# Experts' last step by tiles, relative attention's small arrays and first raw weight loaded during the experts, first rows scaled on VectorE

## The chip, the cores and the metric

The kernel runs on the 8 cores of one Trainium2 chip. Each core computes its own share of the rows without exchanging data with the others. The metric is the device time in microseconds of the slowest core.

## The reference

Four residual layers follow one another: a linear attention, an attention with experts, an attention over the batch with relative positions, and the attention with experts again (C = 256, 8 experts, 8 heads of 128 in the relative attention). The part that matters:

```python
def _layernorm(x, axis=-1, eps=1e-05):
    m = jnp.mean(x, axis=axis, keepdims=True)
    v = jnp.var(x, axis=axis, keepdims=True)
    return (x - m) / jnp.sqrt(v + eps)
...
def _L0_attn_b_ref(x, gamma, beta, Wq, Wv, Wr, u_bias, v_bias, Wout, bout):
    ...
    h = (x - mu) * jax.lax.rsqrt(var + 1e-05) * gamma + beta
    pe = _sinusoid_pe(I, D, x.dtype)[::-1]
    q = (h @ Wq).reshape(I, B, H, F)
    k = (h @ Wq).reshape(I, B, H, F)
    v = (h @ Wv).reshape(I, B, H, F)
    r = (pe @ Wr).reshape(I, H, F)
    content = jnp.einsum('ibnf,jbnf->ijbn', q + u_bias, k)
    pos = jnp.einsum('ibnf,jnf->ijbn', q + v_bias, r)
    pos = _left_shift(pos)
    attn = jax.nn.softmax((content + pos) / sqrt_d, axis=1)
    o = jnp.einsum('ijbn,jbnf->ibnf', attn, v).reshape(I, B, H * F)
    return o @ Wout + bout

def _L0_ffn_ref(src, ...):
    ...
    x = _rmsnorm(src + sa, norm1_w)
    flat = x.reshape(S, C)
    shared = _swiglu(flat @ W_shared_in) @ W_shared_out
    ...
    h = _swiglu(flat @ W1_shared)
    for e in range(E):
        routed = routed + h @ W2_experts[e] * w[:, e:e + 1]
    out = x + (shared + routed).reshape(Bb, Tt, C)
    return _rmsnorm(out, norm2_w)

x = x + _L0_attn_a_ref(_layernorm(x), ...)
x = x + _L0_ffn_ref(_layernorm(x), ...)
x = x + _L0_attn_b_ref(_layernorm(x), ...)
x = x + _L0_ffn_ref(_layernorm(x), ...)
```

## The kernel before

Each layer is a phase with its own buffers and semaphores, and a phase ends with a barrier of all engines. The expert phase (prefix `fe`) takes the sorted token rows in 11 steps of 3 tiles of 128 rows: TensorE makes hidden values and expert outputs, VectorE accumulates, ScalarE sums the squares, GpSimd raises to the power -0.5, adds the residual, and scatters each tile to DRAM by an indirect DMA. The sum of step s is finished during step s+1; after the last step it is finished by itself, three tiles at a time. The relative attention (prefix `ra`) then reads these rows back in 4 groups of 4x128 rows: VectorE measures them, ScalarE normalizes, GpSimd applies gamma and beta, TensorE turns them, and ScalarE and VectorE split them into high and low halves ahead of the query matmuls. Its weights are loaded by SyncE at the start of the phase, in program order, gamma, beta, the identity, the mask and the output bias on one semaphore (`weights_in`), the five arrays for the positions on another (`prep_in`). Raw weights of 1 MB pass through two buffers and are split by a ScalarE copy and a VectorE subtraction.

Of the kernel before, what the change touches and what calls it, by code (L numbers as in the profile page):

```python
# [8 lines left out]
ALU = mybir.AluOpType  # L9
# [7 lines left out]
P = 128  # L17
C = 256
# [1999 lines left out]

def ffn_sorted(nc, sorted_d, out_d, w, res, offsets):

# [7 lines left out]
    with Phase(nc, "fe") as ph:  # L2028
# [19 lines left out]
        ss_ready, ms_ready, rms_ready = sem("ss_ready"), sem("ms_ready"), sem("rms_ready")  # L2048
        out_chain, out_added, idx_ready = sem("out_chain"), sem("out_added"), sem("idx_ready")
        block = ph.ctx.enter_context(nc.Block())  # L2050

# [5 lines left out]
        @block.sync  # L2057
        def _(sp):
            def load(s):
                if s >= SLOTS:  # L2060

                    sp.wait_ge(out_done[s % SLOTS], s // SLOTS * S * 16)
                sp.dma_start(row[:, s % SLOTS], sorted_d[s * W:(s + 1) * W].rearrange("(k p) c -> p k c", p=P)).then_inc(rows_in[s % SLOTS], 16)

            load(0)
            for dst, a in ((ident, w["ident"]), (n2w, w["n2w"].broadcast_to([P, C]))):
                sp.dma_start(dst[:], a).then_inc(weights_in, 16)
            for s in range(1, STEPS):
                load(s)
            for i, s in enumerate(out_done):  # L2070
                sp.wait_ge(s, (STEPS - i + SLOTS - 1) // SLOTS * S * 16)

        @block.gpsimd
        def _(pool):
# [11 lines left out]
            def finish(s):  # L2086
# [6 lines left out]
                for k in range(S):  # L2093
                    nc.gpsimd.indirect_dma_start(out_d, bass.IndirectOffsetOnAxis(ap=idx[:, s % SLOTS, k:k + 1], axis=0),
                                                 row[:, s % SLOTS, k, C:2 * C], None).then_inc(out_done[s % SLOTS], 16)

            def step(s, first, last):
                if not first:
                    pool.wait_ge(ms_ready, s)
                    nc.gpsimd.tensor_tensor(rms[:, :], ms[:, :], nhalf[:, :], ALU.pow).then_inc(rms_ready, 1)  # L2100
                if not last:
                    for n in range(NP):
                        hidden_lo(s, n)
                        if n == 4 and not first:
                            finish(s - 1)
                    places(s)
                else:
                    finish(s - 1)

# [35 lines left out]
        def _(dve):  # L2145
# [31 lines left out]
            def output(s):  # L2177
                dve.wait_ge(rms_ready, s + 1)
                for k in range(S):
                    nc.vector.scalar_tensor_tensor(out=acc[:, k], in0=acc[:, k], scalar=rms[:, k:k + 1], in1=n2w[:, :],  # L2180
                                                   op0=ALU.mult, op1=ALU.mult).then_inc(out_chain, 1)

            def step(s, first, last):
                link = None if first else Chain(dve, ex_chain, s - 1, EXC)
                for k in range(S):
                    if not first:
                        accumulate(link, k, s - 1)
                    if k == 0 and not last:
                        dve.wait_ge(xh_ready, s + 1)
                        nc.vector.tensor_tensor(xl[:, :, :], tp[:, :, 0:W], xh[:, :, :].bitcast(F32), ALU.subtract).then_inc(xl_ready, 1)  # L2190
                if not first:
                    dve.wait_ge(ss_ready, s * S)
                    nc.vector.tensor_scalar(ms[:, :], ss[:, :], 1.0 / C, RMS_EPS, ALU.mult, ALU.add).then_inc(ms_ready, 1)
                if last:
                    output(s - 1)
                    return
                for n in range(NP):
                    pair(s, n, first)
                    if n == 2 and not first:
                        output(s - 1)  # L2200
                    if n == 6:
                        if not first:

                            dve.wait_ge(out_added, s)
                        nc.vector.tensor_copy(acc[:, :, :], row[:, s % SLOTS, :, 0:C]).then_inc(acc_set, 1)
# [549 lines left out]

def relative_attention(nc, x_d, out_d, w):

# [8 lines left out]
    with Phase(nc, "ra") as ph:  # L2766
# [6 lines left out]
        h1, h = sb("h1", [P, B, C]), sb("h", [P, B, C])  # L2773
        ident, gamma, beta, bout = sb("ident", [P, P]), sb("gamma", [P, C]), sb("beta", [P, C]), sb("bout", [P, C])
        wq_hi, wq_lo = sb("wq_hi", [P, CH, FW], F32R), sb("wq_lo", [P, CH, FW], F32R)
        wv_hi, wv_lo = sb("wv_hi", [P, CH, FW], F32R), sb("wv_lo", [P, CH, FW], F32R)
        wo_hi, wo_lo = sb("wo_hi", [P, H, C], F32R), sb("wo_lo", [P, H, C], F32R)
        raw = [sb(f"raw{n}", [P, 2 * FW]) for n in range(2)]
        wr, wqt = sb("wr", [P, CH, FW]), sb("wqt", [P, H, C])

        w9, w9_hi, w9_lo = sb("w9", [P, CH, E * H]), sb("w9_hi", [P, CH, E * H], F32R), sb("w9_lo", [P, CH, E * H], F32R)
        pos_t, r9, ub, vb = sb("pos_t", [P, CH, E - 1]), sb("r9", [P, H, E]), sb("ub", [P, H]), sb("vb", [P, H])
        vr, ones, vrow = sb("vr", [P, H, E - 1]), sb("ones", [P, P]), sb("vrow", [P, B, H])
        vrow2 = sb("vrow2", [P, 2 * B * H])
        tril = sb("tril", [P, NJ, H])
        hT_hi, hT_lo = sb("hT_hi", [P, NT, CH, G], F32R), sb("hT_lo", [P, NT, CH, G], F32R)
# [11 lines left out]

        weights_in, prep_in, consts = sem("weights_in"), sem("prep_in"), sem("consts")
        raw_in = [sem("raw_in0"), sem("raw_in1")]  # L2800
# [11 lines left out]
        SOFT, AT_POS, AT_EXP = 11, 6, 8  # L2812
        NW = 5
        NPREP = 5

# [30 lines left out]
        def _(sp):  # L2846
# [11 lines left out]
            load(0)  # L2858
            for dst, a in ((wr, w["b_wr"]), (pos_t, w["pos_t"]), (ub, w["u_t"]), (vb, w["v_t"]), (wqt, w["b_wqt"])):
                sp.dma_start(dst[:], a).then_inc(prep_in, 16)  # L2860
            load_raw(0)
            for dst, a in ((gamma, w["gamma"].broadcast_to([P, C])), (beta, w["beta"].broadcast_to([P, C])), (ident, w["ident"]),
                           (tril, w["tril"]), (bout, w["bout"].broadcast_to([P, C]))):
                sp.dma_start(dst[:], a).then_inc(weights_in, 16)
            load_raw(1)
# [28 lines left out]
        def _(pool):  # L2894
# [13 lines left out]
            def scale(j):  # L2908

                pool.wait_ge(normalized, (j + 1) * K4)  # L2910
                if j == 0:
                    pool.wait_ge(weights_in, NW * 16)
                if j:
                    pool.wait_ge(turned, j)
                for n, (par, op) in enumerate(((gamma, ALU.mult), (beta, ALU.add))):
# [12 lines left out]
            def step(j, b, known):  # L2928
# [4 lines left out]

                if b == (0 if j == -2 else 3) and known(j + 2):
                    scale(j + 2)
# [4 lines left out]
        def _(act):  # L2940
            def high(n):
                act.wait_ge(raw_in[n % 2], (n // 2 + 1) * 16)
                nc.scalar.copy(flat(raws[n][1][:, :, :]), raw[n % 2][:, :]).then_inc(split_hi, 1)
# [42 lines left out]
            def step(j, b, known):  # L2986
# [7 lines left out]
                if b == 1:  # L2994
                    if known(j - 2):
                        turned_result(j - 2)
                    if j == 0:

                        act.wait_ge(prep, 5)
                        nc.scalar.copy(w9_hi[:, :, :], w9[:, :, :]).then_inc(split_hi, 1)  # L3000
                if b == 2:
                    if j == -2:
                        high(0)
                    if known(j):
# [12 lines left out]
        def _(dve):  # L3017
            def measure_rows(j):
# [11 lines left out]
                nc.vector.tensor_scalar(var[:, :], mv[:, :, 1], 1.0 + LN_EPS, LN_EPS * LN_EPS, ALU.mult, ALU.add).then_inc(var_ready, 1)  # L3030
                nc.vector.tensor_scalar(nmean[:, :], mv[:, :, 0], -1.0, None, ALU.mult).then_inc(var_ready, 1)

            def low(n):
# [66 lines left out]
            def position_rows():  # L3100

                dve.wait_ge(prep_in, NPREP * 16)
                dve.wait_ge(prep_pe, 1)
# [18 lines left out]
            def step(j, b, known):  # L3122
# [3 lines left out]
                if b == 0:  # L3126
                    if known(j - 1):
                        dot(j - 1, 3)
                        soften(j - 1)
                    if j == -2:  # L3130
                        position_rows()
                elif known(j):
                    dot(j, b - 1)
                if b == 1:
                    if j == 0:
                        dve.wait_ge(weights_in, NW * 16)
                        dve.wait_ge(consts, 2)
# [22 lines left out]
        def _(pe):  # L3160
            pe.wait_ge(prep_in, NPREP * 16)
            for n in range(H):
# [5 lines left out]
            def turn(j):  # L3168

                pe.wait_ge(h_ready, 2 * (j + 1))  # L3170
                if j == 0:
                    pe.wait_ge(weights_in, NW * 16)
                else:
                    pe.wait_ge(hT_lo_ready, j)
# [75 lines left out]
            def position_columns():  # L3250
                pe.wait_ge(prep, 3)
                pe.wait_ge(consts, 2)
                nc.tensor.matmul(last_ps[:, 0:H * (E - 1)], ones[:, :], vr[:, :, :].rearrange("p h e -> p (h e)"), start=True,
# [37 lines left out]
def transformer(nc, x_d, out_d, w):  # L3291
# [14 lines left out]
    with expert_weights(nc, "f1") as parts, nc.sbuf_tensor("expert_columns", [1, SORTED // P], I32) as offsets:  # L3306
        ffn_attend(nc, "f1", qk_d, v_d, heads_d, w, parts, N // T * 8, T, ready)
        first.close()
        ffn_sort(nc, xa_d, src_d, heads_d, sorted_d, w, offsets)
        ffn_sorted(nc, sorted_d, xb_d, w, parts, offsets)  # L3310
    relative_attention(nc, xb_d[0:N], xc_d, w)
    ffn_project(nc, "f2", xc_d, src_d, qk_d, v_d, w, T, T // 2)
# [88 lines left out]
```

## Time and profile before

| what | value |
|---|---|
| time, 3 runs | 2263.9, 2263.47, 2261.19 us; median 2263.47 us |
| profiled execution, its own time | 2255.14 us |
| its span (slowest core; cores 2236.5 to 2253.3) | 2253.3 us |
| granted TensorE clock, mean of the slowest core | 0.922 |
| PE busy | 1943.8 us (86%) |
| DVE busy | 1528.4 us (68%) |
| ACT busy | 1020.3 us (45%) |
| POOL busy | 808.2 us (36%) |

PE is TensorE, PEld its weight load, DVE VectorE, ACT ScalarE, POOL GpSimd, SPq the DMA queue of SyncE. The times in the trace are microseconds from the start of the span. The busy shares are averages over all phases; the border between the experts and the relative attention lies at about 1619 to 1663 us, and there the shares are others: between 1631.80 and 1663.10 us PE was busy for 8.96 of 31.30 us.

### The profile page before, as it was taken

Reading aid. Unit: us, or ns where it says so; the run is one execution under the profiler, and the core shown is the slowest. Engines: PE = TensorE matmul, PEld = TensorE weight load, DVE = VectorE, ACT = ScalarE, POOL = GpSimd, SP = SyncE. Lnnn points to the kernel's source line nnn. Section 1 sums busy time; section 2 is a strip of 40 time slices with the busy share of each in tenths; the row PEclk is TensorE's granted clock in tenths of the full one; section 3 lists DMA queues with packets and bytes.
Section 4 is the critical chain, followed back from the end, with each engine's and each line's share of the span. In section 5 each row is a group of like instructions: output and inputs, shape, how many; then the busy total and the mean of one; then the engine's idle time right before and its main releaser. Section 6 shows DMA issues by size and latency. Waiting matters only on the chain. (4 is left out here: it accounts for less than half of the span.)

```text
span 2253.3 us, 33843 instructions; the slowest of 8 cores (2236.5 to 2253.3 us)
## 1 busy us (share of the span) xinstructions
PE 1943.8 (86%) x12162; PEld 1215.7 (54%) x12162; DVE 1528.4 (68%) x3217; ACT 1020.3 (45%) x1526; POOL 808.2 (36%) x943
## 2 busy tenths in 40 slices
PE   5899879999999999995829999999759999538878
PEld 5788732233233333324619898888647777412256
DVE  5787789999999999972834444454337776446543
ACT  3354537778777777774512222122132221116720
POOL 4357864232311212101442334242345542155310
PEclk9999979999999999997759999999869999758979
DMA  4013642222211211105340101000040000343110
GB/s 126 1 64 117 191 131 80 77 64 81 70 35 60 56 39 57 35 16 178 126 152 1 44 22 43 22 27 25 14 132 24 27 19 10 89 122 104 54 40 10
DMA packets 117598, 145.73 MB, mean 65 GB/s; under 512 B 23352, under 2 KB 92216, under 8 KB 116794
## 3 DMA queue, kind: packets, MB, share of 16 engines
q1 hardware_dynamic: 93190, 105.99, 15.0%
q0 software_dynamic: 23168, 36.53, 5.6%
q8 instruction: 99, 1.62, 0.3%
q10 hardware_dynamic: 1076, 1.06, 0.1%
q14 instruction: 65, 0.53, 0.1%
HBM read 94.15 MB, written 49.03 MB: 64 GB/s over the span
## 5 line engine op out<-in xcount | busy, mean ns | idle before, releaser
L1378 ACT ACTIVATE f_fa_probs<-f_fa_score 128x1024 f32<-128x1024 f32 x576 | 562.1, 1023 | 207.6 <-PE f_fa_score L1526 204.9
L1423 DVE TENSOR_REDUCE f_ready_pm<-f_fa_ring 128x1 f32<-128x512 f32 x980 | 611.1, 683 | 21.2 <-PE f_fa_ring L1499 16.8
L1541 PE MATMUL f_fa_acc<-f_fa_probs,f_fa_va 128*32 128x512 f32 (+1 forms) x2112 | 257.2, 559 | 2.5 <-ACT f_fa_probs L1378 1.5
L1526 PE MATMUL f_fa_score<-f_fa_qs,f_fa_ks 64*128 64x512 bf16 (+1 forms) x1408 | 197.8, 384 | 16.0 <-issue 8.8
L1499 PE MATMUL f_fa_ring<-f_fa_ks,f_fa_qs 64*128 64x512 bf16 x704 | 179.0, 395 | 28.6 <-DMA f_fa_qs<-ffn_qk 20.2
L1499 PEld LDWEIGHTS f_fa_ring<-f_fa_ks,f_fa_qs 64*128 64x128 bf16 x704 | 51.0, 93 | 219.6 <-DVE f_ready_pm L1423 127.5
L1280 POOL CAST f_fa_pair<-f_fa_mx 128x16 bf16<-128x16 f32 (+1 forms) x38 | 7.3, 193 | 377.1 <-DVE f_fa_mx L1431 377.1
L2080 POOL TENSOR_TENSOR fe_hl<-fe_v,fe_hh 128x384 fp32r<-128x384 f32 x88 | 88.8, 1016 | 102.6 <-ACT fe_hh L2119 102.4
L2161 DVE SCALAR_TENSOR_TENSOR fe_acc<-fe_ex,fe_row,fe_acc 128x256 f32<-128x256 f32 x132 | 63.9, 484 | 87.4 <-PE fe_ex L2236 84.1
L1526 PE MATMUL f_fa_score<-f_ready_qs,f_ready_ks 64*128 64x512 bf16 (+1 forms) x896 | 122.4, 384 | 0.3
L1526 PEld LDWEIGHTS f_fa_score<-f_fa_qs,f_fa_ks 64*128 64x128 bf16 (+1 forms) x1408 | 70.1, 96 | 78.8 <-issue 23.3
L1423 DVE TENSOR_REDUCE f_fa_pm<-f_fa_ring 128x1 f32<-128x512 f32 x128 | 80.4, 683 | 42.8 <-PE f_fa_ring L1499 42.0
L2926 POOL TENSOR_TENSOR ra_prod<-ra_q 128x1024 f32<-128x1024 f32 x32 | 73.0, 2281 | 100.8 <-ACT ra_q L2967 100.2
L1499 PE MATMUL f_fa_ring<-f_ready_ks,f_ready_qs 64*128 64x512 bf16 x404 | 99.7, 391 | 9.3 <-PEq L59 4.1
L2236 PE MATMUL fe_ex<-f_w_hi,fe_hh 128*128 x264 | 105.0, 398 | 0.2 <-DVE fe_acc L2161 0.2
L2236 PE MATMUL fe_ex<-f_w_lo,fe_hh 128*128 x264 | 102.9, 390 | 0.0
L2236 PE MATMUL fe_ex<-f_w_hi,fe_hl 128*128 x264 | 102.9, 390 | 0.0
L2170 DVE SCALAR_TENSOR_TENSOR fe_th<-fe_th,fe_hp 128x384 f32<-128x384 f32 x88 | 48.5, 552 | 72.3 <-ACT fe_th L2137 72.3
L2137 ACT ACTIVATE fe_th<-fe_hp 128x384 f32<-128x384 f32 x88 | 43.3, 493 | 116.1 <-PE fe_hp L2259 116.1
L1499 PEld LDWEIGHTS f_fa_ring<-f_ready_ks,f_ready_qs 64*128 64x128 bf16 x404 | 29.7, 94 | 121.3 <-DVE f_ready_pm L1423 90.0
L2132 ACT ACTIVATE fe_sq<-fe_acc 128x256 f32<-128x256 f32 x33 | 13.8, 419 | 175.2 <-DVE fe_acc L2157 175.2
L1541 PEld LDWEIGHTS f_fa_acc<-f_fa_probs,f_fa_va 128*32 128x32 f32 x2112 | 42.0, 108 | 85.7 <-issue 55.2
(477 smaller groups left out, 4769.2 us busy)
## 6 DMA issues: line engine op xcount, KB each, us to landing
ffn_qk<-fr_parts SPq DMA_DIRECT2D x96, 128.0 KB, 2.3
f_fa_raw<-w POOLq DMA_DIRECT2D x20, 512.0 KB, 5.2
fe_row<-sorted_rows SPq DMA_DIRECT2D x11, 780.0 KB, 4.4
f_fa_ks<-ffn_qk SPq DMA_DIRECT2D x52, 128.0 KB
f_fa_qs<-ffn_qk SPq DMA_DIRECT2D x72, 64.0 KB
fr_x<-x SPq DMA_DIRECT2D x8, 512.0 KB, 5.8
after_linear<-fr_x SPq DMA_DIRECT2D x8, 512.0 KB, 3.3
ffn_src<-fr_src SPq DMA_DIRECT2D x8, 512.0 KB, 3.2
```

The costliest lines, as they stand in the source:

```text
L1378: nc.scalar.activation(probs[n % 4][:, :, :], score[n % 2][:, :, :], ACT.Exp, scale=SCALE).then_inc(exp_done, 1)
L1423: nc.vector.tensor_reduce(pm[:, j % 2, j // 4, j // 2 % 2:j // 2 % 2 + 1], bank(x)[:, :], AX.X, ALU.max).then_inc(ring_read, 1)
L1499: nc.tensor.matmul(bank(x)[:, :], qs[u % NB][rows, 0, p * P:(p + 1) * P], ks[u % NB][rows, 0, half * G:(half + 1) * G], start=True, stop=T ...
L1526: mm = nc.tensor.matmul(score[n % 2][:, h], ks[u % NB][rows, part, k * P:(k + 1) * P], qs[u % NB][rows, part, queries], start=part == 0, s ...
L1541: mm = nc.tensor.matmul(acc[32 * s:32 * s + 32, :], va[u % NB][:, k, h, :], probs[n % 4][:, h, at:at + HQ], start=k == 0, stop=k == KT - 1)
L2080: nc.gpsimd.tensor_tensor(hl[:, n], v[:, n % 2], hh[:, n].bitcast(F32), ALU.subtract).then_inc(hl_ready, 1)
L2132: nc.scalar.activation(sq[:, :], acc[:, k], ACT.Square, accum_out=ss[:, k:k + 1]).then_inc(ss_ready, 1)
L2137: nc.scalar.activation(th[:, n % 2], hp[n % 2][:, 0, 0:W], ACT.Tanh, scale=0.5).then_inc(tanh_ready, 1)
L2161: link(nc.vector.scalar_tensor_tensor(out=acc[:, k], in0=bank[:, j * C:(j + 1) * C], scalar=row[:, s % SLOTS, k, e:e + 1], in1=acc[:, k], ...
L2170: link(nc.vector.scalar_tensor_tensor(out=th[:, n % 2], in0=th[:, n % 2], scalar=1.0, in1=bank[:, 0, 0:W], op0=ALU.add, op1=ALU.mult))
L2236: mm = nc.tensor.matmul(out, a[:, c, t], r, start=kc == 0 and j == 0, stop=kc == HID // P - 1 and j == 2)
L2926: nc.gpsimd.tensor_tensor(prod[k][:, :], q[:, j % 2, 0], q[:, j % 2, k], ALU.mult).then_inc(prod_ready, 1)
```

## The change

Three things are changed around the border of the two phases. In the experts' last step VectorE and GpSimd finish each tile alone (mean, power, scaling, residual, scatter) as soon as its accumulation is done, where before all three tiles went together. Nine small arrays of the relative attention and the raw query weight (1 MB) get buffers that are allocated ahead of the expert phase, and SyncE loads them during it, after the rows of step 3; the transposed query weight stays in the relative phase, now right behind the first rows, and the value weight follows it. VectorE, not GpSimd, applies gamma and beta to the first 4x128 rows, and ScalarE copies the high half of the query weight as its first work of the phase.

```diff
@@ -2067,6 +2068,10 @@
                 sp.dma_start(dst[:], a).then_inc(weights_in, 16)
             for s in range(1, STEPS):
                 load(s)
+                if s == SLOTS:
+                    for dst, a in following:
+                        sp.dma_start(dst, a).then_inc(following_in, 16)
+            sp.wait_ge(following_in, len(following) * 16)
             for i, s in enumerate(out_done):
                 sp.wait_ge(s, (STEPS - i + SLOTS - 1) // SLOTS * S * 16)
 
@@ -2094,7 +2099,23 @@
                     nc.gpsimd.indirect_dma_start(out_d, bass.IndirectOffsetOnAxis(ap=idx[:, s % SLOTS, k:k + 1], axis=0),
                                                  row[:, s % SLOTS, k, C:2 * C], None).then_inc(out_done[s % SLOTS], 16)
 
+            def finish_tile(s, k):
+
+                pool.wait_ge(ms_ready, s + k + 1)
+                nc.gpsimd.tensor_tensor(rms[:, k:k + 1], ms[:, k:k + 1], nhalf[:, k:k + 1], ALU.pow).then_inc(rms_ready, 1)
+                pool.wait_ge(out_chain, s * S + k + 1)
+                residual = row[:, s % SLOTS, k, C:2 * C]
+                nc.gpsimd.tensor_tensor(residual, residual, acc[:, k], ALU.add).then_inc(out_added, 1)
+                pool.wait_ge(out_added, s + k + 1)
+                pool.wait_ge(idx_ready, s + 1)
+                nc.gpsimd.indirect_dma_start(out_d, bass.IndirectOffsetOnAxis(ap=idx[:, s % SLOTS, k:k + 1], axis=0),
+                                             residual, None).then_inc(out_done[s % SLOTS], 16)
+
             def step(s, first, last):
+                if last:
+                    for k in range(S):
+                        finish_tile(s - 1, k)
+                    return
                 if not first:
                     pool.wait_ge(ms_ready, s)
                     nc.gpsimd.tensor_tensor(rms[:, :], ms[:, :], nhalf[:, :], ALU.pow).then_inc(rms_ready, 1)
@@ -2104,8 +2125,6 @@
                         if n == 4 and not first:
                             finish(s - 1)
                     places(s)
-                else:
-                    finish(s - 1)
 
             steps(step)
 
@@ -2180,20 +2199,30 @@
                     nc.vector.scalar_tensor_tensor(out=acc[:, k], in0=acc[:, k], scalar=rms[:, k:k + 1], in1=n2w[:, :],
                                                    op0=ALU.mult, op1=ALU.mult).then_inc(out_chain, 1)
 
+            def output_tile(s, k):
+                dve.wait_ge(ss_ready, s * S + k + 1)
+                nc.vector.tensor_scalar(ms[:, k:k + 1], ss[:, k:k + 1], 1.0 / C, RMS_EPS, ALU.mult, ALU.add).then_inc(ms_ready, 1)
+                dve.wait_ge(rms_ready, s + k + 1)
+                nc.vector.scalar_tensor_tensor(out=acc[:, k], in0=acc[:, k], scalar=rms[:, k:k + 1], in1=n2w[:, :],
+                                               op0=ALU.mult, op1=ALU.mult).then_inc(out_chain, 1)
+
             def step(s, first, last):
                 link = None if first else Chain(dve, ex_chain, s - 1, EXC)
                 for k in range(S):
                     if not first:
                         accumulate(link, k, s - 1)
+                    if last:
+                        if k == 0:
+                            dve.wait_ge(rms_ready, s - 1)
+                        output_tile(s - 1, k)
                     if k == 0 and not last:
                         dve.wait_ge(xh_ready, s + 1)
                         nc.vector.tensor_tensor(xl[:, :, :], tp[:, :, 0:W], xh[:, :, :].bitcast(F32), ALU.subtract).then_inc(xl_ready, 1)
+                if last:
+                    return
                 if not first:
                     dve.wait_ge(ss_ready, s * S)
                     nc.vector.tensor_scalar(ms[:, :], ss[:, :], 1.0 / C, RMS_EPS, ALU.mult, ALU.add).then_inc(ms_ready, 1)
-                if last:
-                    output(s - 1)
-                    return
                 for n in range(NP):
                     pair(s, n, first)
                     if n == 2 and not first:
@@ -2753,7 +2782,27 @@
 
 
 
-def relative_attention(nc, x_d, out_d, w):
+def relative_arrays(nc, ctx):
+
+    def sb(name, shape):
+        return ctx.enter_context(nc.sbuf_tensor(f"ready_{name}", shape, F32, side="right"))
+
+    H, FE = 8, 128
+    return {"ident": sb("ident", [P, P]), "gamma": sb("gamma", [P, C]), "beta": sb("beta", [P, C]), "bout": sb("bout", [P, C]),
+            "tril": sb("tril", [P, T // P, H]), "wr": sb("wr", [P, CH, H * FE]), "pos_t": sb("pos_t", [P, CH, 8]),
+            "ub": sb("ub", [P, H]), "vb": sb("vb", [P, H]), "raw0": sb("raw0", [P, 2 * H * FE])}
+
+
+def relative_loads(ready, w):
+
+    for name, a in (("wr", w["b_wr"]), ("pos_t", w["pos_t"]), ("ub", w["u_t"]), ("vb", w["v_t"]), ("ident", w["ident"]), ("tril", w["tril"]),
+                    ("gamma", w["gamma"].broadcast_to([P, C])), ("beta", w["beta"].broadcast_to([P, C])),
+                    ("bout", w["bout"].broadcast_to([P, C]))):
+        yield ready[name][:], a
+    yield ready["raw0"][:, :], w["b_wq"].rearrange("p a b -> p (a b)")
+
+
+def relative_attention(nc, x_d, out_d, w, ready):
 
 
...
         var, rstd = sb("var", [P, K4]), sb("rstd", [P, K4])
...
-        ident, gamma, beta, bout = sb("ident", [P, P]), sb("gamma", [P, C]), sb("beta", [P, C]), sb("bout", [P, C])
+        ident, gamma, beta, bout = ready["ident"], ready["gamma"], ready["beta"], ready["bout"]
...
-        wr, wqt = sb("wr", [P, CH, FW]), sb("wqt", [P, H, C])
+        raw = [ready["raw0"], sb("raw1", [P, 2 * FW])]
+        wr, wqt = ready["wr"], sb("wqt", [P, H, C])
 
...
+        pos_t, r9, ub, vb = ready["pos_t"], sb("r9", [P, H, E]), ready["ub"], ready["vb"]
         vr, ones, vrow = sb("vr", [P, H, E - 1]), sb("ones", [P, P]), sb("vrow", [P, B, H])
...
+        tril = ready["tril"]
         hT_hi, hT_lo = sb("hT_hi", [P, NT, CH, G], F32R), sb("hT_lo", [P, NT, CH, G], F32R)
...
@@ -2856,12 +2903,7 @@
                 sp.dma_start(raw[n % 2][:, :], flat(raws[n][0])).then_inc(raw_in[n % 2], 16)
 
             load(0)
-            for dst, a in ((wr, w["b_wr"]), (pos_t, w["pos_t"]), (ub, w["u_t"]), (vb, w["v_t"]), (wqt, w["b_wqt"])):
-                sp.dma_start(dst[:], a).then_inc(prep_in, 16)
-            load_raw(0)
-            for dst, a in ((gamma, w["gamma"].broadcast_to([P, C])), (beta, w["beta"].broadcast_to([P, C])), (ident, w["ident"]),
-                           (tril, w["tril"]), (bout, w["bout"].broadcast_to([P, C]))):
-                sp.dma_start(dst[:], a).then_inc(weights_in, 16)
+            sp.dma_start(wqt[:, :, :], w["b_wqt"]).then_inc(prep_in, 16)
             load_raw(1)
             load(1)
             load_raw(2)
@@ -2908,10 +2950,7 @@
             def scale(j):
 
                 pool.wait_ge(normalized, (j + 1) * K4)
-                if j == 0:
-                    pool.wait_ge(weights_in, NW * 16)
-                if j:
-                    pool.wait_ge(turned, j)
+                pool.wait_ge(turned, j)
                 for n, (par, op) in enumerate(((gamma, ALU.mult), (beta, ALU.add))):
                     nc.gpsimd.tensor_tensor(h[:, :, :], h1[:, :, :] if n == 0 else h[:, :, :],
                                             par[:, :].rearrange("p (o c) -> p o c", o=1).broadcast_to([P, B, C]),
@@ -2931,7 +2970,7 @@
                 if b == 1 and measured_item(j) is not None:
                     power(measured_item(j))
 
-                if b == (0 if j == -2 else 3) and known(j + 2):
+                if b == 3 and known(j + 2) and j > -2:
                     scale(j + 2)
 
             rounds(step)
@@ -2939,7 +2978,8 @@
         @block.scalar
         def _(act):
             def high(n):
-                act.wait_ge(raw_in[n % 2], (n // 2 + 1) * 16)
+                if n:
+                    act.wait_ge(raw_in[n % 2], 16)
                 nc.scalar.copy(flat(raws[n][1][:, :, :]), raw[n % 2][:, :]).then_inc(split_hi, 1)
 
             def turned_in(j):
@@ -2998,9 +3038,9 @@
 
                         act.wait_ge(prep, 5)
                         nc.scalar.copy(w9_hi[:, :, :], w9[:, :, :]).then_inc(split_hi, 1)
+                if b == 0 and j == -3:
+                    high(0)
                 if b == 2:
-                    if j == -2:
-                        high(0)
                     if known(j):
                         take_positions(j)
                     if measured_item(j) is not None:
@@ -3029,6 +3069,15 @@
                 dve.wait_ge(measured, done + 2 * K4)
                 nc.vector.tensor_scalar(var[:, :], mv[:, :, 1], 1.0 + LN_EPS, LN_EPS * LN_EPS, ALU.mult, ALU.add).then_inc(var_ready, 1)
                 nc.vector.tensor_scalar(nmean[:, :], mv[:, :, 0], -1.0, None, ALU.mult).then_inc(var_ready, 1)
+
+            def scale_first():
+
+                dve.wait_ge(normalized, K4)
+                for n, (par, op) in enumerate(((gamma, ALU.mult), (beta, ALU.add))):
+                    nc.vector.tensor_tensor(h[:, :, :], h1[:, :, :] if n == 0 else h[:, :, :],
+                                            par[:, :].rearrange("p (o c) -> p o c", o=1).broadcast_to([P, B, C]),
+                                            op).then_inc(h_ready, 1)
+                    dve.wait_ge(h_ready, n + 1)
 
             def low(n):
                 dve.wait_ge(split_hi, n + 1)
@@ -3099,7 +3148,6 @@
 
             def position_rows():
 
-                dve.wait_ge(prep_in, NPREP * 16)
                 dve.wait_ge(prep_pe, 1)
                 nc.vector.tensor_copy(r9[:, :, 1:E], last_ps[:, 0:H * (E - 1)].rearrange("p (h e) -> p h e", h=H)).then_inc(prep, 1)
                 nc.vector.tensor_copy(r9[:, :, 0], ub[:, :]).then_inc(prep, 1)
@@ -3128,12 +3176,12 @@
                         dot(j - 1, 3)
                         soften(j - 1)
                     if j == -2:
+                        scale_first()
                         position_rows()
                 elif known(j):
                     dot(j, b - 1)
                 if b == 1:
...
@@ -3168,9 +3215,7 @@
             def turn(j):
 
                 pe.wait_ge(h_ready, 2 * (j + 1))
-                if j == 0:
-                    pe.wait_ge(weights_in, NW * 16)
-                else:
+                if j:
                     pe.wait_ge(hT_lo_ready, j)
                 if j >= 3:
                     pe.wait_ge(oT_lo_ready, j - 2)
@@ -3249,6 +3294,7 @@
 
             def position_columns():
                 pe.wait_ge(prep, 3)
+                pe.wait_ge(prep_in, 16)
                 pe.wait_ge(consts, 2)
                 nc.tensor.matmul(last_ps[:, 0:H * (E - 1)], ones[:, :], vr[:, :, :].rearrange("p h e -> p (h e)"), start=True,
                                  stop=True).then_inc(prep_pe, 1)
@@ -3307,8 +3353,11 @@
         ffn_attend(nc, "f1", qk_d, v_d, heads_d, w, parts, N // T * 8, T, ready)
         first.close()
         ffn_sort(nc, xa_d, src_d, heads_d, sorted_d, w, offsets)
-        ffn_sorted(nc, sorted_d, xb_d, w, parts, offsets)
-    relative_attention(nc, xb_d[0:N], xc_d, w)
+        of_relative = ExitStack()
+        ready = relative_arrays(nc, of_relative)
+        ffn_sorted(nc, sorted_d, xb_d, w, parts, offsets, list(relative_loads(ready, w)))
+    relative_attention(nc, xb_d[0:N], xc_d, w, ready)
+    of_relative.close()
     ffn_project(nc, "f2", xc_d, src_d, qk_d, v_d, w, T, T // 2)
     with expert_weights(nc, "f2") as parts:
         ffn_attend(nc, "f2", qk_d, v_d, heads_d, w, parts, 8, T // 2)
```

## Rows read from the trace of the kernel before

**Rows 1.** Timeline, end of the experts: start us, us, engine, line, operation [idle before <-releaser].
```profile
1621.13 1.28 DVE L2180 SCALAR_TENSOR_TENSOR fe_acc<-fe_acc,fe_rms,fe_n2w 128x256 f32<-128x256 f32 x3 [1.00 <-POOL fe_rms L2100]
1622.49 1.80 POOL L2090 TENSOR_TENSOR fe_row<-fe_row,fe_acc 128x768 f32<-128x768 f32 x1 [1.39 <-DVE fe_acc L2180]
1624.58 1.05 POOL L2094 DMA_INDIRECT after_ffn<-fe_row,fe_idx  x1 [0.29 <-POOL fe_row L2090]
...
1627.13 0.96 POOL L2094 DMA_INDIRECT after_ffn<-fe_row,fe_idx  x1 [0.27 <-issue]
```

**Rows 2.** Timeline, start of the relative attention, all engines.
```profile
1640.18 2.08 ACT L2959 ACTIVATE ra_h<-ra_x,ra_shift,ra_rstd 128x256 f32<-128x256 f32 x4 [20.32 <-POOL ra_shift L2906]
...
1651.82 2.29 DVE L3035 TENSOR_TENSOR ra_wq_lo<-ra_raw,ra_wq_hi 128x2048 fp32r<-128x2048 f32 x1
1653.64 2.67 POOL L2916 TENSOR_TENSOR ra_h<-ra_h,ra_gamma 128x1024 f32<-128x1024 f32 x1 [13.49 <-DMA ra_bout<-bout]
...
1658.77 1.97 PE L3179 MATMUL ra_tp<-ra_ident,ra_h 128*128 128x128 f32 x8 [7.55 <-POOL ra_h L2916]
```

More of the change, by code:

```diff
@@ L2016, in _, with ffn_sorted @@
             nc.tensor.matmul(count_ps[:, K4:K4 + 1], ones[:, :], counts[:, TILES:TILES + 1], start=True, stop=True).then_inc(counted, 1)
-def ffn_sorted(nc, sorted_d, out_d, w, res, offsets):
+def ffn_sorted(nc, sorted_d, out_d, w, res, offsets, following):
     S, SLOTS = 3, 3
@@ L2049, in ffn_sorted @@
         out_chain, out_added, idx_ready = sem("out_chain"), sem("out_added"), sem("idx_ready")
+        following_in = sem("following_in")
         block = ph.ctx.enter_context(nc.Block())
@@ L2777, in relative_attention @@
         wo_hi, wo_lo = sb("wo_hi", [P, H, C], F32R), sb("wo_lo", [P, H, C], F32R)
-        raw = [sb(f"raw{n}", [P, 2 * FW]) for n in range(2)]
-        wr, wqt = sb("wr", [P, CH, FW]), sb("wqt", [P, H, C])
+        raw = [ready["raw0"], sb("raw1", [P, 2 * FW])]
+        wr, wqt = ready["wr"], sb("wqt", [P, H, C])
         w9, w9_hi, w9_lo = sb("w9", [P, CH, E * H]), sb("w9_hi", [P, CH, E * H], F32R), sb("w9_lo", [P, CH, E * H], F32R)
-        pos_t, r9, ub, vb = sb("pos_t", [P, CH, E - 1]), sb("r9", [P, H, E]), sb("ub", [P, H]), sb("vb", [P, H])
+        pos_t, r9, ub, vb = ready["pos_t"], sb("r9", [P, H, E]), ready["ub"], ready["vb"]
         vr, ones, vrow = sb("vr", [P, H, E - 1]), sb("ones", [P, P]), sb("vrow", [P, B, H])
         vrow2 = sb("vrow2", [P, 2 * B * H])
-        tril = sb("tril", [P, NJ, H])
+        tril = ready["tril"]
         hT_hi, hT_lo = sb("hT_hi", [P, NT, CH, G], F32R), sb("hT_lo", [P, NT, CH, G], F32R)
@@ L2797, in relative_attention @@
         pos_ps, out_ps = last_ps[:, 0:160], last_ps[:, 256:512]
-        weights_in, prep_in, consts = sem("weights_in"), sem("prep_in"), sem("consts")
+        prep_in, consts = sem("prep_in"), sem("consts")
         raw_in = [sem("raw_in0"), sem("raw_in1")]
@@ L2812, in relative_attention @@
         SOFT, AT_POS, AT_EXP = 11, 6, 8
-        NW = 5
-        NPREP = 5
         block = ph.ctx.enter_context(nc.Block())
@@ L3135, in step @@
                     if j == 0:
-                        dve.wait_ge(weights_in, NW * 16)
                         dve.wait_ge(consts, 2)
@@ L3160, in _ @@
         def _(pe):
-            pe.wait_ge(prep_in, NPREP * 16)
             for n in range(H):
```

## Prediction

> Where the change acts no engine is full: at the border of the two phases one chain runs from the last expert matmul through the scatter, the read-back of the rows, normalizing, scaling and turning to the first query matmul, and all later work of each core hangs on it. What is taken off this chain comes off the time.
>
> The experts' end. Finishing three tiles together costs VectorE 1.28 us, GpSimd's addition 1.80 us, and two scatters ahead of the last one 2.55 us (1624.58 to 1627.13) [rows 1]. With only the last tile left, one scaling is about 0.43 and one addition about 0.6, both a third of their rows, and the two scatters go earlier, under matmuls: 0.85 + 1.2 + 2.55 = 4.6 us saved.
>
> The start of the relative attention. Normalizing ends at 1642.26, but scaling starts only at 1653.64, since GpSimd waits for the last small load: 11.4 us, which go, as these arrays are there before [rows 2]. The two scaling passes take 5.1 us to the turn at 1658.77; VectorE handles 128x2048 in 2.29 us, so I estimate 1.2 us for each pass of 128x1024 and 2.4 for both: 2.7 us saved [rows 2]. The low half of the query weight (2.29 us) then runs on VectorE beside the turn and the high copy, and hardly shows. Later loads, the value and output weights, have less of a head start on the work that needs them; I take up to 1 us back for this. The early loads lie in the experts, where DMA is nearly idle.
>
> Sum: 4.6 + 11.4 + 2.7 - 0.7 = 18.0 us. The strongest way to the other side: ScalarE, in order, meets the value and output weight copies before their data, so that the wait of 11.4 us and the 2.7 us only move behind the first query, and the early loads hold up expert rows for some 8 us: 4.6 saved, 8 lost, 2267 us.
>
> I predict 2245.5 us, 2239 to 2253, with chances of 0.94 faster, 0.04 the same, 0.02 slower.

## The result, and the profile after

The changed kernel takes 2246.82 us (median of 6 runs) against 2263.09 us (median of 6 runs of the kernel before): a ratio of 0.9923, 95% interval 0.9906 to 0.9939. That is 0.0077 x 2263.1 = 17.4 us faster, between 13.8 and 21.3. In two of the six runs of the changed kernel (2321.6 and 2323.7 us) cores 4 to 7 ran slow, at a granted clock of 0.85 to 0.86; such runs are left out of every ratio, which is why the two medians do not give it exactly.

The page of the changed kernel, its head:

```profile
span 2245.0 us, 33850 instructions; the slowest of 8 cores (2228.6 to 2245.0 us)
...
PE 1947.2 (87%) x12162; PEld 1215.4 (54%) x12162; DVE 1537.7 (68%) x3221; ACT 1019.4 (45%) x1526; POOL 805.4 (36%) x945
```

TensorE has as many matmuls as before and is as busy as before (1947.2 us, and 1943.8 before); what went is idle time. The slowest core is now core 4, while before it was core 3. The rows below are core 3's, so that they stand beside [rows 1, 2]; on that core the last accumulation of the experts begins at 1618.9 us before and at 1622.5 after, so that what follows is told by distances, not by clock readings. One of the nine arrays that are now loaded early is not small: it is the position weight, 1 MB like the query weight.

Three more lines of the kernel before, core 3: the last accumulation of the experts, the first row load, and the first query matmul.

```profile
1618.90 0.42 DVE L2157 TENSOR_TENSOR fe_acc<-fe_ex,fe_acc 128x256 f32<-128x256 f32 x1 [0.42 <-PE fe_ex L2236]
...
1631.77 0.36 SPq L2851 DMA_DIRECT2D ra_x<-after_ffn  x1
...
1663.10 0.79 PE L3185 MATMUL ra_queries<-ra_wq_hi,ra_hT_hi 128*128 128x512 f32 x1 [2.36 <-DVE ra_hT_lo L3040]
```

The timeline of the changed kernel, core 3, end of the experts (start us, us, engine, line, operation, [idle before <-releaser]):

```profile
1612.21 1.05 POOL L2111 DMA_INDIRECT after_ffn<-fe_row,fe_idx  x1 [0.29 <-POOL fe_row L2108]
...
1619.08 1.04 POOL L2111 DMA_INDIRECT after_ffn<-fe_row,fe_idx  x1 [0.29 <-POOL fe_row L2108]
...
1622.53 0.42 DVE L2176 TENSOR_TENSOR fe_acc<-fe_ex,fe_acc 128x256 f32<-128x256 f32 x1 [0.42 <-PE fe_ex L2265]
...
1624.45 0.48 DVE L2206 SCALAR_TENSOR_TENSOR fe_acc<-fe_acc,fe_rms,fe_n2w 128x256 f32<-128x256 f32 x1 [0.69 <-POOL fe_rms L2105]
1625.01 0.72 POOL L2108 TENSOR_TENSOR fe_row<-fe_row,fe_acc 128x256 f32<-128x256 f32 x1 [0.60 <-DVE fe_acc L2206]
1626.02 1.04 POOL L2111 DMA_INDIRECT after_ffn<-fe_row,fe_idx  x1 [0.29 <-POOL fe_row L2108]
1630.73 0.36 SPq L2898 DMA_DIRECT2D ra_x<-after_ffn  x1
```

These answer to [rows 1]: one scaling of 0.48 us instead of three in 1.28, an addition of 0.72 instead of 1.80, and of the three scatters two have left at 1612.21 and 1619.08, under the matmuls. From the last scatter to the first row load it is 4.7 us (1626.02 to 1630.73); this piece is left as it was.

The same timeline, start of the relative attention, which answers to [rows 2]:

```profile
1630.78 6.96 PE L3211 MATMUL ra_last<-ready_pos_t,ready_wr 128*128 128x8 f32 x32 [8.36 <-PEq L59]
...
1639.42 2.08 ACT L2999 ACTIVATE ra_h<-ra_x,ra_shift,ra_rstd 128x256 f32<-128x256 f32 x4 [6.77 <-POOL ra_shift L2948]
...
1641.53 1.23 DVE L3077 TENSOR_TENSOR ra_h<-ra_h,ready_gamma 128x1024 f32<-128x1024 f32 x1 [3.62 <-ACT ra_h L2999]
1642.79 1.23 DVE L3077 TENSOR_TENSOR ra_h<-ra_h,ready_beta 128x1024 f32<-128x1024 f32 x1
...
1644.07 1.97 PE L3224 MATMUL ra_tp<-ready_ident,ra_h 128*128 128x128 f32 x8 [6.33 <-DVE ra_h L3077]
...
1644.53 2.28 DVE L3084 TENSOR_TENSOR ra_wq_lo<-ready_raw,ra_wq_hi 128x2048 fp32r<-128x2048 f32 x1
...
1648.40 0.79 PE L3230 MATMUL ra_queries<-ra_wq_hi,ra_hT_hi 128*128 128x512 f32 x1 [2.36 <-DVE ra_hT_lo L3089]
```

Scaling begins 0.03 us after normalizing ends, where 11.4 us lay between them; its two passes take 2.5 us to the turn instead of 5.1. The position matmuls run at once, while the first rows are still on their way.

Two stretches measured on core 3, from the end of the experts to the first query matmul. The columns are the length, busy time of PE, PEld, DVE, ACT and POOL, the granted clock, the DMA share and GB/s. Before:

```profile
1619.00:1663.00 44.00, 8.96 (x40) 8.47 (x40) 7.71 (x21) 6.72 (x9) 12.14 (x11) 0.53 0.52 164
```

After:

```profile
1622.50:1648.40 25.90, 8.93 (x41) 8.47 (x41) 9.55 (x21) 6.81 (x9) 3.81 (x7) 0.56 0.39 133
```

The same 9 us of matmuls now lie in 25.9 us instead of 44, at nearly the same granted clock (0.53 and 0.56; the engine mostly waits in both).

The other cores gained less. In the kernel before, core 4, on the other die, waited half as long for the last small array:

```profile
1631.31 2.07 ACT L2959 ACTIVATE ra_h<-ra_x,ra_shift,ra_rstd 128x256 f32<-128x256 f32 x4 [19.37 <-POOL ra_shift L2906]
...
1638.39 2.34 POOL L2916 TENSOR_TENSOR ra_h<-ra_h,ra_gamma 128x1024 f32<-128x1024 f32 x1 [7.11 <-DMA ra_bout<-bout]
```

Normalizing ends there at 1633.38 and scaling starts at 1638.39, 5.0 us later. By core 0 to 7 this wait was 7.8, 9.0, 9.2, 11.4, 5.0, 5.1, 5.1 and 6.6 us before, 7.4 on the mean, and at most 0.1 after.

### The profile page after: what moved, and what is told of

Read it like the earlier page. It is cut to its first block and busy times, and to the rows that moved or that the text cites. A ratio compares the mean times of both kernels' runs of the same rounds, so it can differ in the third digit from the quotient of the medians.

```text
span 2245.0 us, 33850 instructions; the slowest of 8 cores (2228.6 to 2245.0 us)
## 1 busy us (share of the span) xinstructions
PE 1947.2 (87%) x12162; PEld 1215.4 (54%) x12162; DVE 1537.7 (68%) x3221; ACT 1019.4 (45%) x1526; POOL 805.4 (36%) x945
## 5 line engine op out<-in xcount | busy, mean ns | idle before, releaser
L1423 DVE TENSOR_REDUCE f_ready_pm<-f_fa_ring 128x1 f32<-128x512 f32 x980 | 611.4, 683 | 26.6 <-PE f_fa_ring L1499 22.3
L2151 ACT ACTIVATE fe_sq<-fe_acc 128x256 f32<-128x256 f32 x33 | 13.8, 417 | 175.1 <-DVE fe_acc L2176 175.1
```

The costliest lines, as they stand in the source:

```text
L1423: nc.vector.tensor_reduce(pm[:, j % 2, j // 4, j // 2 % 2:j // 2 % 2 + 1], bank(x)[:, :], AX.X, ALU.max).then_inc(ring_read, 1)
```

## The experiments

All six were read in the same way, each from one profiled execution: starts and ends of these instructions on all 8 cores, and the mean of the cores, in us. The turn is the transposition of the rows by TensorE; the position matmuls are 32 matmuls that make the position vectors. "Tail" is from the start of VectorE's last accumulation in the experts to the issue of the first row load; "stretch" from there to the first query matmul, with its pieces (each piece from start to start, but for the wait, which counts from the end of normalizing; the 2.08 of normalizing itself belong to the stretch as well); "rest" from the first query matmul to the last store of the relative attention.

| kernel | tail | load to statistics | to normalizing | wait for small arrays | scaling to turn | turn to query | stretch | rest |
|---|---|---|---|---|---|---|---|---|
| before | 12.9 | 4.25 | 3.61 | 7.38 | 4.94 | 4.33 | 26.6 | 273.9 |
| changed | 8.2 | 4.97 | 3.61 | 0.03 | 2.54 | 4.33 | 17.6 | 275.1 |
| early loads alone | 12.9 | 5.13 | 4.95 | 0.08 | 4.81 | 4.33 | 21.4 | 275.4 |
| order alone | 12.9 | 3.98 | 3.61 | 0.08 | 11.16 | 4.31 | 25.2 | 273.8 |
| changed, GpSimd scales | 8.2 | 5.20 | 5.01 | 0.08 | 4.81 | 4.33 | 21.5 | 274.0 |
| tail alone | 8.2 | 4.20 | 3.61 | 7.58 | 4.97 | 4.33 | 26.8 | 274.7 |
| GpSimd scales, subtraction held | 8.2 | 5.21 | 3.61 | 0.08 | 4.81 | 4.33 | 20.1 | 274.7 |
| order, position matmuls later | 12.9 | 4.02 | 3.60 | 0.70 | 4.81 | 7.51 | 22.7 | 284.5 |

The kernel before was timed again beside the experiments. Beside the first four it took 2259.95 us (median of 25 runs), and their ratios are against these runs; beside the two with a single run each, it took 2264.49 us in one run.

The start of the experts' matmuls, which none of these edits touches, lies between 1198.7 and 1204.7 us on the mean of the cores from one profiled execution to the next, and the spans scatter with it; the pieces of the table do not. So the stretches carry the verdicts and the times are beside them.

### Early loads alone

```diff
             load(0)
-            for dst, a in ((wr, w["b_wr"]), (pos_t, w["pos_t"]), ... (wqt, w["b_wqt"])):
-                sp.dma_start(dst[:], a).then_inc(prep_in, 16)
-            load_raw(0)
-            for dst, a in ((gamma, ...), (beta, ...), (ident, ...), (tril, ...), (bout, ...)):
-                sp.dma_start(dst[:], a).then_inc(weights_in, 16)
+            sp.dma_start(wqt[:, :, :], w["b_wqt"]).then_inc(prep_in, 16)
```

with the loads placed in the experts as in the change; tail and scaling as before.

> Only the early loads are kept (small arrays and raw query weight during the experts, high half copied first in the phase); the experts end as before and GpSimd scales the first rows. Theory A, the main share of the gain is GpSimd's wait for the last small array, which is gone: on the mean of the 8 cores that wait goes from 7.4 to under 0.2 us, the stretch from the issue of the first row load to the first query matmul from 26.6 to about 20 us, and the rest of the relative phase (first query to last store) stays at 274 to 275 us; time 2253 to 2257 us, about 7 to 10 below the kernel before. Rival B, the phase is bound by the bytes of its loads and the wait only moves to the value and output weights: the stretch to the first query gets shorter, but first query to last store grows by about as much, to 280 us or more, and the time stays within 3 us of the kernel before.

Measured: the wait is gone (7.38 to 0.08 us), the stretch falls by 5.2 to 21.4 us, the rest stays at 275.4. The time is 2255.19 us, ratio 0.9978, interval 0.9947 to 1.001, which is not clear of no change by itself. Theory A holds and B falls, but 5.2 us is less than the 7.3 of the wait: the first rows land 0.9 us later, and between statistics and normalizing 1.3 us came up that no one had expected. The timeline of this kernel, core 3, shows where:

```profile
1659.18 1.04 POOL L2922 TENSOR_TENSOR ra_rstd<-ra_var,ra_nhalf 128x4 f32<-128x4 f32 x1 [6.69 <-DVE ra_nmean L3048]
...
1659.78 2.28 DVE L3052 TENSOR_TENSOR ra_wq_lo<-ready_raw,ra_wq_hi 128x2048 fp32r<-128x2048 f32 x1
1660.30 1.82 POOL L2924 TENSOR_TENSOR ra_shift<-ra_nmean,ra_rstd 128x4 f32<-128x4 f32 x1
1662.15 2.09 ACT L2976 ACTIVATE ra_h<-ra_x,ra_shift,ra_rstd 128x256 f32<-128x256 f32 x4 [7.99 <-POOL ra_shift L2924]
```

A GpSimd multiply of 128x4 values takes 1.82 us and ends at 1662.12, just behind VectorE's large subtraction (1662.06). By core the multiply took 1.45 to 1.82 us. With the weight there early, this subtraction starts before the first rows are normalized.

### Order alone

```diff
             load(0)
+            for dst, a in ((gamma, ...), (beta, ...), (ident, ...), (tril, ...), (bout, ...)):
+                sp.dma_start(dst[:], a).then_inc(weights_in, 16)
             for dst, a in ((wr, w["b_wr"]), (pos_t, w["pos_t"]), ... (wqt, w["b_wqt"])):
                 sp.dma_start(dst[:], a).then_inc(prep_in, 16)
             load_raw(0)
-            for dst, a in ((gamma, ...), (beta, ...), (ident, ...), (tril, ...), (bout, ...)):
-                sp.dma_start(dst[:], a).then_inc(weights_in, 16)
```

> The kernel before with one edit: gamma, beta, identity, mask and output bias are issued ahead of the position arrays, the transposed and the raw query weight, right behind the first rows; nothing is loaded earlier than the phase. Theory A1, the wait is a matter of place in the queue (small arrays behind 3 MB): GpSimd's wait falls from 7.4 us to under 1, but the first query then waits for the low half of the query weight, which stands on VectorE behind the position rows; row load to first query about 21.5 us instead of 26.6, time about 5 us lower. Theory A2, it is a matter of bytes: with all 4 MB still in the same queue after the barrier, the small arrays take their time wherever they stand, GpSimd still waits 5 us or more, and row load to first query stays at 25.5 us or more.

Measured: the wait falls to 0.08 us on every core, so it was the place in the queue (A1) and not the bytes (A2). But the stretch is 25.2 us and the time 2260.23, ratio 0.9991 (0.9964 to 1.0018): of 7.3 us only 1.4 are kept, and the 21.5 us and the 5 us of time that A1 expected are missed. The timeline of core 3 has the reason:

```profile
1629.74 2.34 POOL L2916 TENSOR_TENSOR ra_h<-ra_h,ra_gamma 128x1024 f32<-128x1024 f32 x1 [2.19 <-ACT ra_h L2959]
1632.16 2.35 POOL L2916 TENSOR_TENSOR ra_h<-ra_h,ra_beta 128x1024 f32<-128x1024 f32 x1
...
1633.35 6.99 PE L3164 MATMUL ra_last<-ra_pos_t,ra_wr 128*128 128x8 f32 x32 [26.11 <-DMA ra_wqt<-b_wqt]
...
1640.19 1.95 PE L3179 MATMUL ra_tp<-ra_ident,ra_h 128*128 128x128 f32 x8
```

The scaled rows are ready at 1634.51, but the turn starts only at 1640.19, without any idle time of TensorE before it: it stands behind the 32 position matmuls, which wait for two weights of 1 MB and take 7 us. A second gate lay right behind the first.

### The change without VectorE's scaling

```diff
-                if b == 3 and known(j + 2) and j > -2:
+                if b == (0 if j == -2 else 3) and known(j + 2):
                     scale(j + 2)
...
-                        scale_first()
                         position_rows()
```

> The changed kernel with one part undone: GpSimd applies gamma and beta to the first rows again. If the three parts add up, only the time from the start of scaling to the turn changes, from 2.5 to 4.9 us on every core, row load to first query is 17.6 + 2.4 = 20.0 us, and the experts' last accumulation to the row load stays at 8.2 us; time 2 to 3 us above the changed kernel. Rival: the low half of the query weight, which runs on VectorE in the meantime, is what the first query waits for, so that undoing the part costs less than 0.5 us.

Measured: 2246.3 us, ratio 0.9939 (0.9915 to 0.9964). The expected 2 to 3 us of time do not show: the changed kernel's ratio, 0.9923 (0.9906 to 0.9939), overlaps it, so only the stretch can tell. The stretch is 21.5 us instead of 17.6, so the part is worth 3.9 and not 2.4 us. The passes account for 2.3 (2.54 to 4.81); 1.4 is the same held-up multiply as with the early loads alone (statistics to normalizing 5.01 us), and the row landing differs by 0.2. The rival falls, and "only the passes" falls too.

### GpSimd scales, VectorE's subtraction held back

The kernel of the section before, with one more edit:

```diff
                     if j == -2:
+                        dve.wait_ge(h_ready, 2)
                         low(0)
```

> The changed kernel with GpSimd scaling the first rows, and one more edit: VectorE holds the low half of the query weight (128x2048, 2.28 us) back until GpSimd has finished scaling. Without this edit GpSimd's 128x4 multiply for the shift took 1.76 us instead of 0.20 and ended within 0.1 us of VectorE's subtraction. Theory A, the subtraction holds GpSimd up while it runs: the multiply is back at 0.20 us on all cores, first statistics to normalizing at 3.6 us instead of 5.0, scaling stays at 4.8, and row load to first query is 20.1 us instead of 21.5. Rival B, the multiply is slow for another reason that came with the early loads (ScalarE's early copy, other traffic at that time): it stays at 1.7 us and the stretch at 21.5 us.

Measured: statistics to normalizing is 3.61 us again and the stretch 20.1, as theory A has it. Core 3's timeline:

```profile
1636.70 0.20 POOL L2948 TENSOR_TENSOR ra_shift<-ra_nmean,ra_rstd 128x4 f32<-128x4 f32 x1
...
1643.89 2.29 DVE L3076 TENSOR_TENSOR ra_wq_lo<-ready_raw,ra_wq_hi 128x2048 fp32r<-128x2048 f32 x1 [8.00 <-POOL ra_h L2956]
```

The early copy and the early loads are as before in this kernel; only the subtraction moved, and the multiply is back at 0.20 us. The time was 2240.95 us in its one run; the stretches decide.

### The tail alone

The kernel before with only the edit of the experts' last step:

```diff
-                else:
-                    finish(s - 1)
...
+                if last:
+                    for k in range(S):
+                        finish_tile(s - 1, k)
+                    return
```

> The kernel before with only the experts' last step finished tile by tile. If its saving stands by itself: last accumulation to first row load 8.2 us instead of 12.9 on every core, all behind it as before (26.6 us to the first query), time 4 to 5 us lower. Rival: the saving is swallowed, because the row load then starts while the cores of the chip collide in their loads, and GpSimd's wait for the small arrays grows by as much: 12.9 to 8.2, but 26.6 to 30 us or more, time within 1.5 us of the kernel before.

Measured: the tail is 8.2 us on every core, the stretch 26.8 (the wait 7.6), the time 2253.63 us, ratio 0.9964 (0.9939 to 0.999). The 4.7 us stand by themselves; the rival falls. The time fell by more than 4 to 5 us (0.0036 x 2260 = 8.1), but its interval, 2.3 to 13.8, holds 4.7.

### Order, with the position matmuls later

The kernel of "Order alone", with one more edit:

```diff
-            pe.wait_ge(prep_in, NPREP * 16)
-            for n in range(H):
-                for c in range(CH):
-                    mm = nc.tensor.matmul(last_ps[...], wr[...], pos_t[:, c, :], ...)
-            mm.then_inc(prep_pe, 1)
...
             def position_columns():
+                pe.wait_ge(prep_in, NPREP * 16)
+                for n in range(H):
+                    for c in range(CH):
+                        mm = nc.tensor.matmul(last_ps[...], wr[...], pos_t[:, c, :], ...)
+                mm.then_inc(prep_pe, 1)
                 pe.wait_ge(prep, 3)
```

VectorE's `position_rows()` goes from round -2 to round 0.

> The kernel before with the five small arrays issued right behind the first rows, as in the run that changed the order alone, and one more edit: TensorE's 32 position matmuls, which wait for 2 MB of weights and take 7.0 us, stand behind the first query's matmuls instead of ahead of everything, and VectorE's position rows go with them. Theory A, with the order changed the first rows' turn stood behind these matmuls in TensorE's queue: scaling to turn goes from 11.2 to 4.8 us, and row load to first query from 25.2 to about 21.3 us, where the low half of the query weight, still loaded in the phase, is the next thing to wait for. Rival B, the turn waited for something else (GpSimd's result, the identity): it stays at 10 us or more after the start of scaling and the stretch at about 25 us. In both the position matmuls come back behind the first query, so first query to last store grows by some 3 to 7 us; the time says little and the stretch decides.

Measured: scaling to turn is 4.81 us again instead of 11.16, so the turn had stood behind the position matmuls (A). The stretch is 22.7 us, 1.4 above the estimate. Half of that is a wait for the small arrays that stayed on two cores (1.6 and 3.5 us, 0.08 on the others), although they stand as early in the queue as with the order alone: their place is the main thing, but not all. The next gate is the query weight, as these lines of core 3 show:

```profile
1652.46 1.97 PE L3172 MATMUL ra_tp<-ra_ident,ra_h 128*128 128x128 f32 x8 [28.02 <-POOL ra_h L2916]
1654.87 1.90 ACT L2943 CAST ra_wq_hi<-ra_raw 128x2048 fp32r<-128x2048 f32 x1 [7.29 <-DMA ra_raw<-b_wq]
1656.80 2.29 DVE L3035 TENSOR_TENSOR ra_wq_lo<-ra_raw,ra_wq_hi 128x2048 fp32r<-128x2048 f32 x1 [12.81 <-ACT ra_wq_hi L2943]
1659.01 1.22 DVE L3040 TENSOR_TENSOR ra_hT_lo<-ra_tp,ra_hT_hi 128x1024 fp32r<-128x1024 f32 x1
```

The turn is over at 1654.43, and the low half of the rows, which the query needs, starts only at 1659.01, behind the subtraction of the query weight.

The rest grew by 10.6 us, more than the 3 to 7 expected, and the one time was 2276.25 us, beside 2264.49 for the kernel before: the work moved behind the first query costs there more than it saves in front.

## Why the prediction was right, and where its terms were off

**The main cause.** The kernel is 17.4 us faster (ratio 0.9923, interval 0.9906 to 0.9939) because the chain between the last expert matmul and the first query matmul, on which no engine is full and all later work hangs, became shorter: on the mean of the 8 cores from 39.5 to 25.8 us, on the core that was the slowest in the profile of the kernel before from 44.2 to 25.9. The largest piece is the wait of the first rows for the last small array of the phase: 7.4 us on the mean, 11.4 on that core, and 0.03 after. With only the loads moved into the experts, this wait was gone too (0.08 us), and the first query matmul came 5.2 us sooner after the first row load.

The parts, on the mean of the cores: the wait 7.4, the experts' tail 4.7, the faster scaling passes 2.4, less 0.7 for the first rows, which land later: 13.7 us (the terms are rounded). The measured 17.4 (13.8 to 21.3) is more. The metric is the slowest core, and the difference sits there: averaged over its 8 cores instead, an execution took 2247.9 us with the kernel before (21 executions beside the experiments) and 2235.5 with the changed one (the 4 that enter its ratio), 12.4 less, which is near the 13.7 (such averages scatter by some 2 us themselves: with the loads alone moved it was 3.1 less, where the chain gave 5.2). Why the slowest core gained more than the mean stays open. It is not that the wait picks the slowest core: in the profile before, core 3 (2253.3 us) had waited 11.4 us and its part of the chain became 18.3 us shorter, but core 5, with 2253.0 us as good as equally slow, had waited 5.1, and its part became 11.9 shorter.

**The time and its direction were right, the size in part by luck.** 2245.5 us were forecast, 18.0 less; 2246.8 were measured, 17.4 less by the ratio. But the chain gave 13.7 us on the mean of the cores: one term was 4.0 us too large, and the slowest core gained more than the mean.

**The experts' end was right.** The step held that three tiles finished together cost two scalings, two thirds of an addition and two scatters, 4.6 us. With the tile-by-tile end alone put into the kernel before, the piece from the last accumulation to the first row load fell from 12.9 to 8.2 us on every core, the wait behind it stayed (7.4 and 7.6 us), and the time ratio was 0.9964 (0.9939 to 0.999). Inside the 4.7 us two small errors offset each other: the addition gave 1.08 us instead of 1.2, and the power -0.5, for one tile instead of three, gave 0.31 us that stood in no term.

**The wait of 11.4 us was right for one core of one execution and too large for the eight.** The step held that GpSimd's wait for the last small load goes as a whole. It did, but its length was read from the slowest core of the profile, and this wait for a DMA differed by core: 5.0 to 11.4 us, 7.4 on the mean. This is the term that was mis-sized. In another execution with the same loads (the one with the tile-by-tile end alone) the same core waited 6.9 us.

**"These arrays are there before, so the wait goes" left out a second gate.** With the small arrays only moved ahead in the same queue the wait went as well (7.38 to 0.08 us), and yet the stretch from the first row load to the first query fell by only 1.4 us and the time by nothing measurable (ratio 0.9991, 0.9964 to 1.0018). The rows were scaled earlier, but TensorE still had to run 32 position matmuls ahead of their turn, which wait for two 1 MB weights: scaling to turn took 11.2 us instead of 4.9. With these matmuls moved behind the first query it took 4.8 again. The change passes this gate because it loads the position weight during the experts too and takes the transposed query weight out of what the matmuls wait for, so that they run while the rows are still on their way. And the query weight, also loaded early, is the gate behind that one: with the order changed and the position matmuls moved, but this weight still loaded in the phase, the stretch stayed at 22.7 us. That ScalarE now copies its high half first was not tested by itself.

**The scaling term of 2.7 us was near, and its reason incomplete.** The step held that VectorE's two passes take 2.4 us where GpSimd's took 5.1. They took 2.5, and the mean gain was 2.4 us (4.94 to 2.54). But undoing this part of the change alone costs 3.9 us of the stretch (17.6 to 21.5); the times do not resolve it (ratio 0.9939, 0.9915 to 0.9964, beside 0.9923). The early query weight lets VectorE's 2.28 us subtraction start ahead of the normalizing, and while it ran, a GpSimd multiply of 128x4 values on the chain took 1.45 to 2.08 us by core, 1.6 on the mean, instead of 0.20. With the subtraction held back until after the scaling, GpSimd still scaling, the stretch was 20.1 us. So VectorE's scaling also keeps the subtraction off the chain, by its place in VectorE's order. That explains too why the early loads alone, though the whole wait went, gave 5.2 us: 7.3 less 1.3 for the held-up multiply less 0.9 for later rows, plus 0.1 in the passes.

This agrees with the Trainium skill, page "SBUF — State Buffer", section "Who interferes with whom": a VectorE instruction with two SBUF inputs contends with a GpSimd instruction that reads SBUF, over a pair of ports that the page calls an exclusive lock, and the order of issue decides who is held up. Here the multiply was issued after the subtraction and ended 0.06 us behind it (1662.12 and 1662.06 us). The trace does not bear out a lock for the whole of every instruction: the 128x4 power that GpSimd had issued before (1659.18 to 1660.22) was still running when the subtraction started at 1659.78, and both took their usual 1.04 and 2.28 us.

**The give-back of up to 1 us was about right, for another reason.** The sum took 0.7 us of it, and laid it to the value and output weights. These did not hold up the first query; what came back was 0.7 us in the landing of the first rows (4.25 to 4.97 us from their load to their statistics). It came with the early loads: the four kernels that have them show 4.97 to 5.21 us, the four others 3.98 to 4.25. Why was not isolated. In the changed kernel two loads of 1 MB are issued right behind the rows (on core 3 at 1631.14 and 1631.69, the rows at 1630.73), in the kernel before one (1632.18, the rows at 1631.77) and the next 3.2 us after the rows, which may be the reason. Behind the first query the phase took 275.1 us instead of 273.9; the kernels without early loads and with the position matmuls in their place lie at 273.8 to 274.7 and those with early loads at 274.0 to 275.4, so that a loss there of up to 1 us can be neither shown nor excluded.

**The way to a slower kernel did not come.** It held that the wait would only move behind the first query and that the early loads would hold up the experts. From the first expert matmul to the last accumulation the experts took 417.3 us instead of 416.8, and 416.7 in the three other kernels with early loads. The wait did not move either: from the first query matmul to the last store the phase took 275.1 us, 1.2 more, where 7.4 us had gone in front.

## What to carry to other kernels

Ahead of a load moved early, list every gate of the chain behind it, engine queues in program order included: removing the first of three gates alone gave 1.4 us of 7.3, since the next stood right behind. A wait for a DMA is to be read on all cores before it is put into a sum, since here it was 5.0 to 11.4 us for the same instruction; and where whole executions scatter by more than the effect, stretches between fixed instructions, as a mean of the cores, show parts of 1 us that times don't. Work that becomes possible earlier also starts earlier, and may then run beside a short instruction of the chain on another engine; its place in the queue is part of the change.

## What the runs showed of the hardware

- A 128x4 multiply on GpSimd that was issued during a 128x2048 subtraction on VectorE (both inputs in SBUF, 2.28 us) took 1.45 to 2.08 us by core instead of 0.20, to 0.06 us after the end of the subtraction; with the subtraction moved away it was 0.20 again.
- The other order held up VectorE. On core 4 of the kernel before, the subtraction was issued 0.13 us after GpSimd's 128x1024 pass and took 4.43 us instead of 2.28, ending 2.14 us after the pass; so it was in all 8 such cases of two kernels.

```profile
1640.81 2.41 POOL L2916 TENSOR_TENSOR ra_h<-ra_h,ra_beta 128x1024 f32<-128x1024 f32 x1
1640.94 4.43 DVE L3035 TENSOR_TENSOR ra_wq_lo<-ra_raw,ra_wq_hi 128x2048 fp32r<-128x2048 f32 x1
```

- The same small loads, behind the same 3 MB, landed 5.0 to 5.1 us after the end of normalizing on three cores of one die (6.6 on the fourth) and 7.8 to 11.4 on the four cores of the other, in one execution. With the tail alone changed, the wait was 6.1 to 8.4 us on the first die and 6.6 to 9.4 on the other: the wait varied from one execution to the other and was no fixed property of a die.
- Two passes over 128x1024 fp32 values took 1.23 us each on VectorE and 2.34 on GpSimd (2.67 and 2.34 on core 3 before).
